# Flamingo block with a mixture of experts: the residual loads of the last eleven batches move from SyncE to ScalarE

**Trace summary.** One profiled execution on the slowest core, in us unless ns is written; L12 is line 12 of the kernel. 1 busy time (PEld: TensorE's weight loads), 2 busy tenths in 40 slices (PEclk: granted clock), 3 DMA queues, 4 the chain that ended last, 5 costly groups with the idle time before them and its releaser, 6 DMA issues.

```text
span 785.5 us, 17887 instructions
## 1 busy us (share of the span) xinstructions
PE 669.8 (85%) x5232; PEld 457.4 (58%) x5232; DVE 553.6 (70%) x1541; ACT 379.9 (48%) x706; POOL 294.7 (38%) x406
## 2 busy tenths in 40 slices
PE   3789999999999999999889599999999989889700
PEld 2445554444545445454444388988998978778500
DVE  3577878777877778787886456677766757777735
ACT  2366666666756666666655223333333334444300
POOL 4123445454545454444534500000000023777664
PEclk9999999999999999999999789999999999999955
DMA  4623434333334344343322564444446465999997
GB/s 155 210 85 88 137 130 142 123 130 125 128 124 129 126 136 129 135 139 127 111 69 108 203 239 149 161 137 161 147 150 214 142 209 162 354 352 366 318 352 282
DMA packets 67847, 135.15 MB, mean 172 GB/s; under 512 B 8640, under 2 KB 12736, under 8 KB 67520
## 3 DMA queue, kind: packets, MB, share of 16 engines
q1 hardware_dynamic: 46432, 81.28, 30.9%
q0 software_dynamic: 10240, 33.56, 11.8%
q10 hardware_dynamic: 11104, 19.42, 8.2%
HBM read 76.04 MB, written 58.20 MB: 171 GB/s over the span
## 4 chain that ended last, share of the span: by engine, by line
PE 71%; DVE 12%; POOL 5%; issue 5%; DMA 4%; ACT 1%; another core or an unknown queue 0%; ACTq 0%; DVEq 0%; POOLq 0%; SPq 0%
PE s_ps L985 12%; DVE nmax L770 8%; PE bank_a L964 8%; PE st_ps L1008 7%; PE st_ps L1118 4%; PE st_ps L1120 4%; PE st_ps L1119 4%; PE s_ps L1102 4%; PE bank_c L1025 3%; PE bank_b L973 3%; PE st_ps L1016 3%; POOL y_late L514 2%; PE bank_c L1131 2%; PE bank_b L1131 2%; PE bank_b L1132 2%
## 5 line engine op out<-in xcount | busy, mean ns | idle before, releaser
L770 DVE TENSOR_REDUCE nmax<-s_ps 128x8 f32<-128x1024 f32 x128 | 156.3, 1221 | 90.6 <-PE s_ps L985 87.1
L985 PE MATMUL s_ps<-k_t,q_t 32*128 32x256 f32 x1024 | 152.9, 416 | 38.3 <-DVE nmax L770 33.6
L545 ACT ACTIVATE probs<-st_ps 128x1024 f32<-128x1024 f32 x128 | 131.0, 1023 | 111.3 <-PE st_ps L1016 109.3
L1008 PE MATMUL st_ps<-q_t,k_t 32*128 32x512 f32 x512 | 145.3, 642 | 1.1 <-ACT probs L545 0.7
L985 PEld LDWEIGHTS s_ps<-k_t,q_t 32*128 32x128 f32 x1024 | 91.5, 192 | 88.6 <-DVE nmax L770 44.1
L493 POOL DMA_INDIRECT y<-expert_out,rows_all x42 | 42.3, 1007 | 192.8 <-DMA expert_out<-y_sb 183.0
L1118 PE MATMUL st_ps<-w_hi,zh 128*128 x312 | 95.3, 305 | 0.8 <-DVE zl L891 0.8
L1119 PE MATMUL st_ps<-w_lo,zh 128*128 x312 | 88.5, 284 | 0.0
L1120 PE MATMUL st_ps<-w_hi,zl 128*128 x312 | 88.3, 283 | 0.0
L629 ACT ACTIVATE t_sb<-u_sb 128x256 f32<-128x256 f32 x78 | 32.6, 418 | 92.8 <-DVE u_sb L899 84.8
L470 POOL DMA_INDIRECT slots<-z,slot_i x64 | 64.3, 1004 | 16.4 <-issue 16.1
(11 more groups left out here) (149 smaller groups left out, 1427.7 us busy)
## 6 DMA issues: line engine op xcount, KB each, us to landing
expert_out<-y_sb SPq DMA_DIRECT2D x78, 256.0 KB
z_s<-slots ACTq DMA_DIRECT2D x74, 256.0 KB
x_in<-in_x SPq DMA_DIRECT2D x32, 256.0 KB, 2.7
wst<-in_w SPq DMA_DIRECT2D x32, 256.0 KB, 2.6
x_res<-in_x SPq DMA_DIRECT2D x32, 256.0 KB
x_scratch<-x_res SPq DMA_DIRECT2D x32, 256.0 KB, 2.0
r_in<-x_scratch SPq DMA_DIRECT2D x21, 256.0 KB
out<-r_in SPq DMA_DIRECT2D x21, 256.0 KB
```

The lines of the kernel that those rows point to most:

```text
L545: a.activation(out, st_ps[:, :].rearrange("t (k n) -> t k n", k=2), ACT.Exp, scale=HD ** -0.5).then_inc(exp_done[half], 1)
L770: v.tensor_reduce(out, s_ps[:, :].rearrange("s (r g c t) -> s r g c t", r=2, g=2, c=2), X_AXIS, ALU.max, negate=True).then_inc(max_done, 1)
L985: last = t_.matmul(s_ps[:, HALF * rr + 2 * P * gg:HALF * rr + 2 * P * (gg + 1)], q_t[r2][row:row + ROWS32, P * g_:P * (g_ + 1)], k_t[r2][r ...
L1008: t_.matmul(st_ps[:, HALF * rr:HALF * (rr + 1)], k_t[r][row:row + ROWS32, P * i:P * (i + 1)], q_t[r][row:row + ROWS32, :], start=True, sto ...
```

**Old kernel.**

| | us |
|---|---|
| median of 3 runs | 791.43 |
| the three runs | 788.95, 791.43, 797.99 |
| the profiled execution, its time | 787.21 |
| the profiled execution, its span in the trace | 785.5 |
| PE busy | 669.8 (85%) |
| DVE (VectorE) busy | 553.6 (70%) |
| ACT (ScalarE) busy | 379.9 (48%) |
| POOL (GpSimd) busy | 294.7 (38%) |

**Task.**

```python
def reference(x, ctx_512, g_xattn, g_ffn, Wg1, Wg2, Wup, bup, Wdown, bdown):
    # 32 query heads, 8 key/value heads of 16; keys and values are both ctx_512
    x = x + tanh(g_xattn[0]) * xattn(layernorm(x), ctx_512, ctx_512)
    # feed-forward on xt = layernorm(x), 4096 tokens
    logits = tanh(xt @ Wg1.T) @ Wg2.T                  # 8 experts
    scores = softmax over the top 2 logits, 0 elsewhere
    h = silu(einsum('td,ehd->teh', xt, Wup) + bup)     # 256 hidden per expert
    down = einsum('teh,eoh->teo', h, Wdown) + bdown
    return x + tanh(g_ffn[0]) * einsum('te,teo->to', scores, down)
```

**Patch.** SyncE no longer loads `r_late` after its wait for the last second layer (`dn_done`). ScalarE does so in the step TILES + 2 of its tile loop, behind the scaling of the last mixed batch, with a wait for the last first layer (`up_done`). The number of loads, their sizes and their semaphores stay.

```diff
@@ SyncE
             tile_pipeline(sp, tile_step)
-            sp.wait_ge(dn_done, TILES)
-            for i in range(NB):
-                sp.dma_start(r_late[i][:, :], x2_d[NA + i:NA + i + 1, :, :].rearrange("a s d -> (a s) d")
-                             ).then_inc(r_late_in[i], 16)
             for s in (TILES + 4, TILES + 5):
                 for m in mixed_at(s - 3):
                     store_mixed(m)
@@ ScalarE, tile_step
                     act.wait_ge(y2_loaded[m % YRING], 16 * (m // YRING + 1))
                     a.activation(y2[m % YRING][:, :], y2[m % YRING][:, :], ACT.Copy,
                                  scale=coef[1][:, m:m + 1]).then_inc(scaled, 1)
+                if s == TILES + 2:
+                    act.wait_ge(up_done, TILES)
+                    for i in range(NB):
+                        act.dma_start(r_late[i][:, :], x2_d[NA + i:NA + i + 1, :, :].rearrange("a s d -> (a s) d")
+                                      ).then_inc(r_late_in[i], 16)
 
             tile_pipeline(act, tile_step)
```

**Estimate beforehand.** The end was taken as bound by the last expert store, GpSimd's 22 gathers and the last vector operation. +1.9 +0.4 -0.7, about +1.6 us on 791.43, gave 793.0 us, range 788.0 to 797.5.

**Outcome.** Slower: a run takes 0.99% more time than it did.

| | kernel before | kernel after |
|---|---|---|
| first timed runs, median (4 each), us | 790.47 | 799.43 |
| their range, us | 788.95 to 797.99 | 794.92 to 802.34 |
| ratio after / before, 95% interval | | 1.0099 [1.0059, 1.0140] |
| second set (10 of after, 31 of before), ratio | | 1.0014 [0.9962, 1.0066] |
| third set (12 of after, 23 of before), ratio | | 1.0075 [1.0038, 1.0112] |

The kernel became slower. The three ratios differ because single executions of either kernel, with nothing edited, spread over more than 12 us. Taken over all executions, 26 of after have a mean of 798.61 us and 70 of before one of 793.87: 4.7 us slower, 0.6%, with two standard errors of 1.8 us.

A forecast was written before the change was run, and what follows sets the result against it.

The forecast's parts named there:

- The direction and the mechanism: At the kernel's end, loads contending with the last expert store delay GpSimd's gathers: slower by about 1.6 us.
- What bounds the end: Last 45 us: last expert store, 22 gathers, last vector operation; 32.7 us from first gather to that operation, nothing removed.
- The residuals start about 4.1 us earlier: Eleven 256 KB loads, issued by SyncE at 747.41, would go out on ScalarE after its last scaling, at 743.28.
- The delay of the last store: Last expert store takes about 4.2 us instead of 2.36 beside the loads, so GpSimd's gathers start 1.9 us later.
- The DMA share of 0.85: Stretch around the last expert stores that the loads would join: DMA engines already 0.85 busy at 286 GB/s.
- The 0.4 us for a store further ahead: An earlier store, which the last y_sb waits for, may add up to 1 us; counted as +0.4 us.
- The credit of 0.7 us for earlier free DMA engines: Loads leave the DMA engines earlier, so the last gathers may land some tenths sooner; counted as -0.7 us.

**Why the prediction was wrong.**

It forecast 793.0 us, in a range of 788.0 to 797.5, with 0.91 on a change within 1%. Measured were 799.43 us in the first four runs, 797.6 as the median of all 26, where the range ended at 797.5. The direction and the mechanism held; the size did not, and the range was too narrow. That the first four came out as high as 799.43 is in part chance.

**The main cause of the measured outcome.** The eleven loads of 256 KB now run beside the last store of the expert outputs, for whose landing GpSimd waits before its 22 late gathers. In three traces that store took 6.0, 6.7 and 8.8 us, in two traces of the kernel before 2.4 and 3.5 us. From the issue of that store to the first gather it is 7.9 us on the mean against 3.7, which is 4.2 us, and the timed difference over all executions is 4.7 us, give or take 1.8. With a wait that lets ScalarE load only once both last stores have landed, the store took 2.8 us again and the kernel 793.2 us, where the kernel before took 793.0 and the change 798.3 beside it.

**What bounds the end: right.** The prediction said that the end is set by the last expert store, 22 gathers of GpSimd one behind the other, and the last vector operation, and that no residual is waited for. From the first gather to the end it was 36.0 and 37.0 us before, 36.2 to 36.9 us after. With the loads held back until both last stores had landed, they went out 6.9 us after ScalarE's last copy of `hh`, the input of the second layer, where the change has them at that copy, and that stretch was 35.4 us: no residual was waited for.

**The residuals start about 4.1 us earlier: right in kind, 1.0 us short.** The prediction let ScalarE's first load wait for the end of its last scaling. The load went out 0.3 us ahead of that scaling's start (745.76 and 746.03). Counted from the last `hh` copy, it is 5.1 us earlier than before (747.41 - 742.29 against 745.76 - 745.75). The lead over the last store was 4.4 us, where the prediction's numbers gave 746.36 - 743.28 = 3.1.

**The delay of the last store: the term that was mis-sized.** The step that failed is "If the last one takes about 4.2 us too, GpSimd starts its gathers 1.9 us later": measured were 4.2 us later on the mean. The 4.2 us of the store in it came from an earlier one that met the ordinary traffic of the tile loop. Eleven loads queued at once are heavier: with them the last store took 2.6 to 6.4 us longer. The DMA share of 0.85 from 745 to 750 us, which the prediction read as the traffic that the loads would join, was a mean over a nearly empty stretch and one in which the loads themselves ran; only up to 746.4 us, when the last store was issued, was the traffic dense without them, 0.95 from 743.3 us on (before; columns: stretch, its length, busy us of PE, PEld, DVE, ACT, POOL, PEclk, DMA share, GB/s):

```profile
746.40:747.40 1.00, 0.00 (x0) 0.00 (x0) 0.59 (x1) 0.00 (x0) 0.26 (x1) 1.00 0.33 125
747.40:749.50 2.10, 0.00 (x0) 0.00 (x0) 0.00 (x0) 0.00 (x0) 1.01 (x2) 0.90 0.97 303
```

Rows of before allow an estimate of the most that the loads can add. SyncE issued the eleven in 6.18 us, which is 2.9 MB in 6.2 us or about 470 GB/s, above the 404 GB/s that its busiest stretch, 765 to 770 us, moved. At 404 GB/s they fill the engines for about 7 us, and a store queued beside them may lose up to that. The Trainium skill, "DMA: Bandwidth & Descriptors", section "Queues, rings and completion order", says that each DMA engine goes round-robin between the queue rows it has work for. The traces agree in kind: while the store was under way both queues moved packets, with 67.3% and 37.4% of the engines' time. In the kernel before the loads stood behind the store in the same queue and started 1.05 and 1.19 us later, and the store took 2.4 and 3.5 us.

**The 0.4 us for a store further ahead: not seen.** From the last copy of `hh` to the issue of the last store it was 4.1 and 4.9 us before, and 4.4, 3.9 and 3.6 us after.

**The credit of 0.7 us for earlier free DMA engines: wrong.** The last gather took 5.71 and 5.52 us before and 5.46, 4.70 and 4.94 us after, but the stretch from the first gather to the end became no shorter. From the start of the first gather to that of the last it was 26.9 and 28.1 us before and 27.4, 28.3 and 28.7 us after, 1.28 to 1.36 us for each, so what the last one won was lost between the issues of the others.

**The rest of the first difference.** The first four runs of each put 9.0 us between the medians, twice what the end of the kernel explains. The rest is put down to chance, since over all executions the means are 4.7 us apart, not 9. In one set of 31 executions of the kernel before, 18 lie between 787 and 794 us and 13 between 798 and 801.5, and none between. The traces show one place where such time goes. The windows of the first trace of before, and then of its second, near the end of the attention phase:

```profile
425.00:430.00 5.00, 4.91 (x36) 2.23 (x32) 3.13 (x9) 3.17 (x5) 3.07 (x3) 1.00 0.30 111
```

```profile
420.00:430.00 10.00, 9.34 (x33) 3.61 (x33) 4.01 (x23) 4.45 (x6) 3.26 (x5) 0.56 0.28 96
```

In the second the clock is at half (0.50 of full, 1.2 instead of 2.4 GHz) for most of that stretch, and the first expert tile is 6.6 us later (469.42 against 462.86). The second trace of the change has the same: 0.50 from 425 to 430 us, and its first tile 4.3 us later than that of the first trace of before. Of all eight traces the four with this fall have spans of 795.3 to 803.1 us, the four without it 785.5 to 795.1. The 3.5 us that the profiled pair differed by ahead of the loads came mostly from a stall at 640 us after which the clock stood at 0.50: in VectorE's writes of `y_sb`, one tile ahead of it was 0.4 us apart in the two (634.19 and 634.55), and five tiles on it was 3.0 (655.27 and 658.26). In four traces the clock fell there, behind a wait of ScalarE for `hh` of 4.1 us each time; in the other four, one of them of the changed kernel, that wait was 2.7 to 3.5 us and the clock stayed full. All four with the fall are of kernels in which ScalarE loads the residuals, though the loads come 100 us later. With one trace of the change on the other side this may be chance, and none of the runs isolates it.

**What stays open.** With ScalarE loading in the same moment as the last store, that store took 5.6 us in the one trace, but ten timed runs showed no loss (ratio 0.9978 [0.9930, 1.0026]). How much of the loss remains at that place is therefore not known. Nor is it shown what spares the store in the kernel before: that the loads are in its own queue, or that they start about 1.1 us behind it. The loads on another queue at that distance, which would tell, were not run. By its nearest traces the stretch from the last copy of `hh` to the end is only 1.4 us longer with the change (46.1 and 47.5 us), so the size of the loss rests on the executions and the means, 4.7 us give or take 1.8.

**What to carry to other kernels.**

Before a bulk of loads is moved earlier, look which small transfer somebody waits for in the new place. Here loads that started 1.1 us behind it in its own queue left it at 2.4 and 3.5 us, and loads that started 3.6 to 4.4 us ahead of it on a second queue made it 6.0 to 8.8. Bound the price by the bytes that will be queued at once over the bandwidth of the busiest stretch, here about 7 us, instead of taking it from a store that met ordinary traffic. And with a spread of 12 us between single executions, a difference of 4 us is read from a stretch that both traces have in common, such as from the last copy to the end, in more than one trace of each kernel, since here that stretch differed by 2.9 us between two traces of the kernel before, and only then from the times.

**What the runs showed of the hardware.**

- In the three traces of the change the first load, which stands behind an activation in ScalarE's program, went out before that activation started: 745.76 against 746.03, and again 751.32 against 751.59 and 745.04 against 745.31. Had the load needed what the activation writes, its place in the program would not have been enough. Here it did not.
- Eleven loads of 256 KB took 5.7 and 6.2 us to issue on SyncE in the two traces of the kernel before. On ScalarE they took 5.7 us once both last stores had landed, and 6.8 to 7.9 us beside other traffic.
- The same store of 256 KB took from 2.36 to 8.78 us in the eight traces, which differ in what else was queued. The Trainium skill, "DMA: Bandwidth & Descriptors", section "Issuing engines are not separate DMA queues", says that DMAs of all issuing engines run on the same 16 engines and interleave. The traces agree: with both queues at work the engines moved 403 GB/s from 753 to 757 us of the change, no more than the 404 GB/s of the busiest stretch of before, and the store took 6.02 us in place of 2.36.
- TensorE's granted clock fell to half between 420 and 425 us in the second trace of the change, with PE busy 4.88 of these 5 us and 4.45 of the 5 us ahead of them. It stayed full in the first trace of before, with 4.34 and 4.91 of 5 us busy in the same windows. Two further traces were alike in this count, 4.33 of these 5 us and 5.00 of the 5 us ahead: the clock fell in the second trace of before (0.62 on the mean of 420 to 425 us) and stayed full with the loads held back until the stores had landed. Why it falls in one execution and not in another stays open.
